# Top-16 cross attention: a one-input mask on VectorE, the product on GpSimd, the division after the value matmuls

### What is the reference?

```python
scores = jnp.einsum('bqhd,bkhd->bhqk', q, k) / jnp.sqrt(jnp.float32(D)).astype(h.dtype)
top_s, top_i = jax.lax.top_k(scores, TOPK)          # TOPK = 16, H = 16 heads, D = 8
attn = jax.nn.softmax(top_s, axis=-1)
v_bh = jnp.transpose(v, (0, 2, 1, 3))
vg = jnp.take_along_axis(v_bh[:, :, None, :, :], top_i[..., None], axis=3)
o = jnp.einsum('bhqk,bhqkd->bqhd', attn, vg).reshape(B, L, C)
return o @ w_co + b_co
...
def _ln(x):
    m = x32.mean(-1, keepdims=True)
    v = jnp.mean((x32 - m) ** 2, axis=-1, keepdims=True)
    return ((x32 - m) * jax.lax.rsqrt(v + EPS)).astype(x.dtype)
```

### What was edited?

VectorE's `select` becomes a compare with one input, for 8 heads at once, in place in `Sb` (a mask of ones and zeros); it no longer waits for the exponential. GpSimd's product now takes the mask instead of the reciprocal (`keep_top`). The reciprocal is widened from 16 heads to 128 channels by GpSimd (`widen`), turned by TensorE into the same PSUM bank as the unnormalised output, copied out with it by ScalarE, and GpSimd multiplies the two (`divide`). The value bias goes through `w_co` once, in the set-up, into the bias of the gated output. Because GpSimd now reads `Sb`, the last step of each `top16` waits for the product of the sequence before. `top16(i2, 1, 0)` moves behind `softmax_sum(i2, 0)`. In the layer norms `(x - mean) * rstd` replaces `x * rstd + (-mean * rstd)`, one small GpSimd instruction less for each.

```diff
-            def norm_top(pair, b, c):
+            def keep_top(pair, b, c):
                 h = 4 * c
+                pool.wait_ge(E_ok, after(pair, 8, 4 * b + c + 1))
+                pool.wait_ge(sel_ok, after(pair, 4, 2 * b + c // 2 + 1))
+                pool.wait_ge(pe_pcT, after(pair - 1, 8, 4 * b + c + 1))
+                g.tensor_tensor(P[:, b, h:h + 4, :], E_[:, h:h + 4, :], Sb[:, h:h + 4, :], ALU.mult).then_inc(P_ok, 1)
+
+            def widen(pair, b):
                 pool.wait_ge(rc_ok, after(pair, 2, b + 1))
-                pool.wait_ge(sel_ok, after(pair, 8, 4 * b + c + 1))
-                pool.wait_ge(pe_pcT, after(pair - 1, 8, 4 * b + c + 1))
-                g.tensor_tensor(P[:, b, h:h + 4, :], E_[:, h:h + 4, :],
-                                rc[:, h:h + 4, None].to_broadcast([L, 4, LC]), ALU.mult).then_inc(P_ok, 1)
+                if b == 0:
+                    pool.wait_ge(pe_o2, after(pair - 1, 2))
+                else:
+                    pool.wait_ge(pe_o2, after(pair, 2, 1))
+                pool.sem_inc(passed, 1)
+                g.tensor_copy(rcw[:, :, :], rc[:, :, None].to_broadcast([L, NH, D])).then_inc(rcw_ok, 1)
+
+            def divide(pair, b):
+                pool.wait_ge(ocu_ok, after(pair, 2, b + 1))
+                pool.wait_ge(pe_y2, after(pair - 1, 1))
+                g.tensor_tensor(ocT[:, b, :], ocu[:, b, 0, :], ocu[:, b, 1, :], ALU.mult).then_inc(ocT_ok, 1)
...
                 if 3 in live:
-                    norm_top(i3, 0, 0)
+                    widen(i3, 0)
+                    keep_top(i3, 0, 0)
...
-                    norm_top(i3, 1, 0)
-                    norm_top(i3, 1, 1)
-                    norm_top(i3, 1, 2)
-                    norm_top(i3, 1, 3)
+                    keep_top(i3, 1, 0)
+                    keep_top(i3, 1, 1)
+                    widen(i3, 1)
+                    divide(i3, 0)
+                    keep_top(i3, 1, 2)
+                    keep_top(i3, 1, 3)
...
                 if 2 in live:
                     shift(i2, 0, 1)
+                if 3 in live:
+                    divide(i3, 1)
...
+                if b == 0:
+                    dve.wait_ge(P_ok, after(pair - 1, 8, 4 + c + 1))
+                else:
+                    dve.wait_ge(P_ok, after(pair, 8, c + 1))
                 for h in hs:
                     dve.wait_ge(max2_ok, after(pair, 2 * NH, b * NH + h + 1))
                     dve.sem_inc(passed, 1)
                     v.match_replace(Sb[:, h, :], top[:, b, h, 8:16], S1[:, h % 4, :], GONE).then_inc(rep2_ok, 1)
 
-            def select(pair, b, c):
-
-                h = 4 * c
-                dve.wait_ge(rep2_ok, after(pair, 2 * NH, b * NH + h + 4))
-                dve.wait_ge(E_ok, after(pair, 8, 4 * b + c + 1))
-                v.scalar_tensor_tensor(E_[:, h:h + 4, :], Sb[:, h:h + 4, :], GONE / 2, E_[:, h:h + 4, :],
-                                       ALU.is_lt, ALU.mult).then_inc(sel_ok, 1)
+            def select(pair, b, q):
+
+                h = 8 * q
+                dve.wait_ge(rep2_ok, after(pair, 2 * NH, b * NH + h + 8))
+                v.tensor_scalar(Sb[:, h:h + 8, :], Sb[:, h:h + 8, :], GONE / 2, None, ALU.is_lt).then_inc(sel_ok, 1)
...
                     select(i2, 0, 0)
                     top16(i2, 0, 3)
                     select(i2, 0, 1)
-                    top16(i2, 1, 0)
                 if 0 in live:
                     prototypes_max(i)
                 if 1 in live:
@@ -816,6 +828,7 @@
                     prototypes_sum(i)
                 if 2 in live:
                     softmax_sum(i2, 0)
+                    top16(i2, 1, 0)
                 if 1 in live:
                     window_shift(i1, 1)
...
             def oc_copy(j, b):
                 act.wait_ge(pe_o2, after(j, 2, b + 1))
-                a.activation(ocT[:, b, :], bank(OC_BANK[b], C, 0, L), ACT.Identity, bias=col("b_kv", 1)) \
-                    .then_inc(ocT_ok, 1)
+                act.wait_ge(ocT_ok, after(j - 1, 2, b + 1))
+                a.copy(ocu[:, b, :, :], two(bank(OC_BANK[b], C, 0, 2 * L))).then_inc(ocu_ok, 1)
...
-                r.then_inc(pe_o2, 1)
+                pe.wait_ge(rcw_ok, after(j, 2, b + 1))
+                back_to(bank(OC_BANK[b], C, L, 2 * L), rcw[:, :, :].rearrange("p h d -> p (h d)")).then_inc(pe_o2, 1)
```

More of the change, by code:

```diff
@@ L84, in pixart_layers_kernel @@
         modb = sb("modb", C, NM - NBK, 2)
-        bso = sb("bso", C, 1)
+        bso, bco = sb("bso", C, 1), sb("bco", C, 1)
         x0 = sb("x0", L, 2, C)
         c0 = sb("c0", LC, 2, C)
-        st0, mv0, ln0 = sb("st0", L, 2, 6), sb("mv0", L, 2, 2), sb("ln0", L, 4, 2)
+        st0, mv0, ln0 = sb("st0", L, 2, 6), sb("mv0", L, 2, 2), sb("ln0", L, 3, 2)
         z0 = sb("z0", L, 2, C)
@@ L112, in pixart_layers_kernel @@
         zb = sb("zb", L, 2, C)
-        t0, t1, t2, dl = sb("t0", L, 2, C), sb("t1", L, 2, C), sb("t2", L, 2, C), sb("dl", L, 2, C)
+        t0, t2, dl = sb("t0", L, 2, C), sb("t2", L, 2, C), sb("dl", L, 2, C)
         x1 = sb("x1", L, 2, C)
-        st1, mv1, ln1 = sb("st1", L, 2, 6), sb("mv1", L, 2, 2), sb("ln1", L, 4, 2)
+        st1, mv1, ln1 = sb("st1", L, 2, 6), sb("mv1", L, 2, 2), sb("ln1", L, 3, 2)
         z1 = sb("z1", L, 2, C)
@@ L130, in pixart_layers_kernel @@
         xA, xM, xB = sb("xA", L, 2, C), sb("xM", L, 2, C), sb("xB", L, 2, C)
-        st2, mv2, ln2 = sb("st2", L, 2, 6), sb("mv2", L, 2, 2), sb("ln2", L, 4, 2)
+        st2, mv2, ln2 = sb("st2", L, 2, 6), sb("mv2", L, 2, 2), sb("ln2", L, 3, 2)
         z2 = sb("z2", L, 2, C)
@@ L151, in pixart_layers_kernel @@
         pcT = sb("pcT", LC, NH, L)
+        ocu = sb("ocu", C, 2, 2, L)
         ocT = sb("ocT", C, 2, L)
+        rcw = sb("rcw", L, NH, D)
         y2T = sb("y2T", C, 2, L)
         x3 = sb("x3", L, 2, C)
-        st3, mv3, ln3 = sb("st3", L, 2, 6), sb("mv3", L, 2, 2), sb("ln3", L, 4, 2)
+        st3, mv3, ln3 = sb("st3", L, 2, 6), sb("mv3", L, 2, 2), sb("ln3", L, 3, 2)
         z3 = sb("z3", L, 2, C)
@@ L226, in pixart_layers_kernel @@
         u_ok, m1_ok, d1_ok = sems("u_ok m1_ok d1_ok")
-        sel_ok, = sems("sel_ok")
+        sel_ok, ocu_ok, rcw_ok = sems("sel_ok ocu_ok rcw_ok")
         max1_ok, rep1_ok, max2_ok, rep2_ok = sems("max1_ok rep1_ok max2_ok rep2_ok")
@@ L431, in normalise @@
                 g.tensor_tensor(ln[:, 1, :], mv[:, :, 0], minus[0:L, :], ALU.mult).then_inc(ln_ok, 1)
-                pool.wait_ge(ln_ok, after(pair, 4, 1))
+                pool.wait_ge(ln_ok, after(pair, 3, 1))
                 g.tensor_tensor(ln[:, 2, :], ln[:, 0, :], mhalf[0:L, :], ALU.pow).then_inc(ln_ok, 1)
-                pool.wait_ge(ln_ok, after(pair, 4, 3))
-                g.tensor_tensor(ln[:, 3, :], ln[:, 1, :], ln[:, 2, :], ALU.mult).then_inc(ln_ok, 1)
-                pool.wait_ge(ln_ok, after(pair, 4))
+                pool.wait_ge(ln_ok, after(pair, 3))
                 pool.sem_inc(passed, 1)
                 for b in range(2):
-                    g.tensor_scalar(z[:, b, :], x[:, b, :], ln[:, 2, b:b + 1], ln[:, 3, b:b + 1], ALU.mult, ALU.add) \
+                    g.tensor_scalar(z[:, b, :], x[:, b, :], ln[:, 1, b:b + 1], ln[:, 2, b:b + 1], ALU.add, ALU.mult) \
                         .then_inc(z_ok, 1)
@@ L511, in body @@
                 if 3 in live:
-                    norm_top(i3, 0, 1)
-                    norm_top(i3, 0, 2)
+                    keep_top(i3, 0, 1)
+                    keep_top(i3, 0, 2)
                     shift(i3, 1, 1)
                     shift(i3, 1, 2)
-                    norm_top(i3, 0, 3)
+                    keep_top(i3, 0, 3)
                     shift(i3, 1, 3)
@@ L597, in conditions @@
                 v.tensor_tensor(bso[:, :], bank(4, C, 511, 512), col("b_so"), ALU.add).then_inc(su_dve, 1)
-                dve.wait_ge(su_dve, 5)
-                for n, b in ((1, bso[:, 0:1]), (2, col("b_co")), (3, col("b_m2"))):
+                v.tensor_tensor(bco[:, :], bank(4, C, 510, 511), col("b_co"), ALU.add).then_inc(su_dve, 1)
+                dve.wait_ge(su_dve, 6)
+                for n, b in ((1, bso[:, 0:1]), (2, bco[:, 0:1]), (3, col("b_m2"))):
                     t = 3 * (n - 1)
@@ L651, in softmax_sum @@
                 if b == 0:
-                    dve.wait_ge(P_ok, after(pair - 1, 8))
+                    dve.wait_ge(rcw_ok, after(pair - 1, 2))
                 else:
-                    dve.wait_ge(P_ok, after(pair, 8, 4))
+                    dve.wait_ge(rcw_ok, after(pair, 2, 1))
                 v.reciprocal(rc[:, :], lc[:, :]).then_inc(rc_ok, 1)
@@ L665, in experts @@
                 dve.wait_ge(t0_ok, after(i, 2, b + 1))
-                add(1, t0, t1).then_inc(t1_ok, 1)
+                add(1, t0, t0).then_inc(t1_ok, 1)
                 dve.wait_ge(t1_ok, after(i, 2, b + 1))
-                add(2, t1, t2).then_inc(t2_ok, 1)
+                add(2, t0, t2).then_inc(t2_ok, 1)
             def residual(i):
@@ L757, in body @@
                 if 3 in live:
```

(11 more changed lines are left out.)

### What does the profiler show before the change?

How to read it: one execution, slowest core, us unless ns; L and a number is a source line. 1 busy time by engine, 2 the same in 40 slices (tenths; PEclk the granted TensorE clock), 3 DMA queues, 4 the chain that set the end, 5 groups by cost and what they waited for, 6 DMA issues and landing times. The chain is left out here.

```text
span 540.2 us, 13328 instructions
## 1 busy us (share of the span) xinstructions
PE 426.4 (79%) x3497; PEld 297.5 (55%) x3497; DVE 408.9 (76%) x2038; ACT 342.4 (63%) x800; POOL 259.6 (48%) x428
## 2 busy tenths in 40 slices
PE   2685669759899978988998799889998984766346
PEld 2564527436756765666566656565667543534234
DVE  1323043899989998979898989798999899498900
ACT  0424526548778867967787778777887773566233
POOL 4500200425575566635754575457554563637432
PEclk9759679989999999989999999999999998698568
DMA  7200000101010101010101010101010001000000
GB/s 248 69 1 20 6 11 14 30 22 29 2 32 21 38 2 33 23 34 1 32 21 35 1 31 21 36 1 30 21 36 12 5 21 36 19 2 20 1 2 10
DMA packets 21417, 13.88 MB, mean 26 GB/s; under 512 B 6228, under 2 KB 20874, under 8 KB 21354
## 3 DMA queue, kind: packets, MB, share of 16 engines
q1 hardware_dynamic: 17650, 9.22, 6.6%
q10 hardware_dynamic: 3112, 1.97, 1.3%
q0 software_dynamic: 592, 2.03, 1.0%
HBM read 6.06 MB, written 1.05 MB: 13 GB/s over the span
## 5 line engine op out<-in xcount | busy, mean ns | idle before, releaser
L467 POOL TENSOR_TENSOR E_<-S,top 128x480 f32<-128x480 f32 x64 | 63.8, 1002 | 76.1 <-DVE top L624 75.8
L486 POOL TENSOR_TENSOR P<-E_,rc 128x480 f32<-128x480 f32 x64 | 66.8, 1059 | 20.4 <-DVE E_ L643 13.2
L624 DVE MAX8 top<-S 128x8 f32<-128x120 f32 x256 | 53.4, 270 | 16.2 <-ACT S L938 16.0
L636 DVE MATCH_REPLACE8 Sb<-top,S 128x120 f32<-128x120 f32 x256 | 65.5, 267 | 0.0
L628 DVE MATCH_REPLACE8 S<-top,S 128x120 f32<-128x120 f32 x256 | 65.5, 266 | 0.0
L1195 PE MATMUL ps<-kbdc,qcT 128*128 128x480 f32 x128 | 59.6, 575 | 0.7 <-ACT qcT L1040 0.7
L632 DVE MAX8 top<-S 128x8 f32<-128x120 f32 x256 | 53.0, 268 | 0.0
L1198 PE MATMUL ps<-ident,P 128*120 128x128 f32 x256 | 42.4, 299 | 11.7 <-POOL P L486 11.2
L1198 PEld LDWEIGHTS ps<-ident,P 128*120 128x120 f32 x256 | 32.4, 150 | 27.4 <-issue 16.0
L1195 PE MATMUL ps<-kbd,q1T 128*64 128x512 f32 x128 | 37.2, 685 | 11.7 <-issue 11.5
L430 POOL TENSOR_SCALAR ln<-mv 128x2 f32<-128x2 f32 x32 | 9.0, 281 | 74.3 <-issue 68.1
(11 more groups left out here) (206 smaller groups left out, 1048.3 us busy)
## 6 DMA issues: line engine op xcount, KB each, us to landing
kbd<-k1T SPq DMA_DIRECT2D x128, 8.0 KB
kbdc<-kcT SPq DMA_DIRECT2D x128, 7.5 KB
ew<-in_L_xcond_e_w ACTq DMA_DIRECT2D x1, 1152.0 KB
xM<-xA SPq DMA_DIRECT2D x8, 128.0 KB, 2.1
xB<-xM SPq DMA_DIRECT2D x8, 128.0 KB
c<-in_ctx SPq DMA_DIRECT2D x8, 120.0 KB, 2.2
vcM<-vcA SPq DMA_DIRECT2D x8, 120.0 KB, 2.9
vcB<-vcM SPq DMA_DIRECT2D x8, 120.0 KB, 2.5
```

The costliest lines, as they stand in the source:

```text
L467: g.tensor_tensor(E_[:, h:h + 4, :], S[:, b, h:h + 4, :], top[:, b, h:h + 4, 0:1].to_broadcast([L, 4, LC]), ALU.subtract) \
L486: g.tensor_tensor(P[:, b, h:h + 4, :], E_[:, h:h + 4, :], rc[:, h:h + 4, None].to_broadcast([L, 4, LC]), ALU.mult).then_inc(P_ok, 1)
L624: v.max(top[:, b, h, 0:8], S[:, b, h, :]).then_inc(max1_ok, 1)
L636: v.match_replace(Sb[:, h, :], top[:, b, h, 8:16], S1[:, h % 4, :], GONE).then_inc(rep2_ok, 1)
```

### What were the times without the change?

| | before |
|---|---|
| time, median of 3 (lowest to highest) | 542.05 us (540.58 to 543.01) |
| span of the profiled execution | 540.2 us |
| PE busy | 426.4 us (79%), 3497 matmuls |
| VectorE (DVE) busy | 408.9 us (76%), 2038 instructions |
| ScalarE (ACT) busy | 342.4 us (63%), 800 instructions |
| GpSimd (POOL) busy | 259.6 us (48%), 428 instructions |
| DMA | 13.88 MB, mean 26 GB/s |

### What happened to the run time?

Run time went up by 6.0%.

The changed kernel takes 575.49 us (median of 4, 574.46 to 577.03) against 542.53 us for the kernel before in the same runs: a ratio of 1.0596, 95% interval 1.0559 to 1.0634. It is 33 us slower, where 530 us had been forecast, with a range up to 544 us.

The account below looks back on a forecast made before the run. VectorE was taken to set the pace, TensorE next; 44.1 us of selects become 20 us of compares, saving 24 us, of which half counts: 542 less 12 gives 530 us, range 518 to 544 us.

Parts of the forecast that it names:

- The price of the compare: On VectorE, 32 one-input compares over 960 elements: about 0.48 ns an element, 0.62 us each, 20 us in all.
- VectorE sets the pace: With all four stages at work, VectorE is the busiest engine: 29.7 us of 32, against TensorE's 28.5.
- half of the 24 us: Of the 24 us taken off VectorE, only half shortens the kernel: 542 less 12 gives 530 us.
- That group then fills the waits behind it: The moved top16 group fills VectorE's waits behind the prototypes' maximum, before which it waits 17.5 us in total for TensorE.
- It has the room: GpSimd, busy 18.2 us of 32, can take 32 more small instructions, at no more than 25 us.
- the 64 products: GpSimd's 64 products stay at about 1.06 us each.
- the 32 small instructions: GpSimd gains 32 small instructions of at most 779 ns, 25 us, less a small instruction out of each layer norm.
- The time on the other side: Moved group waits 3 to 4 us for GpSimd's first product in 8 passes: near 549 us; slower by over 0.5%: 0.13.

### Why was the prediction wrong?

**The main cause.** Two places in fixed orders of work cost the 33 us by which the changed kernel is slower (575.49 against 542.53 us), not any engine's amount of work. The one is that a group of top-16 steps on VectorE was moved from ahead of the prototypes' maximum to directly ahead of `window_shift(i1, 1)`; the other is that GpSimd's second division stands behind a shift that waits for VectorE. With the group back in its old place (a mask buffer of 20 heads in place of 16 allows it), the division ahead of the shift, and every part of the mask and of the division kept, the kernel takes 541.98 us, the time before (ratio 1.0000, interval 0.9971 to 1.0029). It takes that time because two small terms cancel there: the mask's gain of 7.6 us and 7.4 us that the division still costs. The two places, measured in the changed kernel:

| | second division behind the shift | second division ahead of it |
|---|---|---|
| top16 group moved | 575.5 us (the change) | 564.9 us |
| top16 group in its old place | 559.9 us | 542.0 us |

Undoing the move is worth 15.6 us alone and 22.9 us with the division repaired; exchanging the division is worth 10.6 us alone and 17.9 us with the move undone. Each repair is worth 7 us more when the other is made.

**The price of the compare was nearly right.** About 20 us were forecast for the 32 compares, 0.62 us each, from one-input instructions of 16 and 256 elements. A compare took 0.65 us when GpSimd left it alone and up to 1.22 us when not; all took 23.9 us, 0.767 us each, and replaced 44.1 us of selects.

**"VectorE sets the pace" held less than it seemed.** The forecast counted on half of the 24 us that VectorE would save. The mask without the division and without the move took 534.55 us, 1.3% under the kernel before. Even that is 7.6 us of the 20 saved: three steady passes of the loop, from one sum of the router to the next, took 55.9, 54.2 and 55.7 us in it and 55.7, 54.8 and 54.9 us before, so the gain fell in the passes that fill and empty the pipeline. In the steady passes VectorE was busy for about a microsecond less (48.7 against 49.8 us in the one compared), and the three together were no shorter (165.8 against 165.4 us), with TensorE's clock at 1.2 GHz for 3.4 us more: there VectorE's amount of work did not set the pace by itself.

**"That group then fills the waits behind it" was the step that failed.** The prediction saw VectorE waiting for TensorE before the prototypes' maximum, a wait that it would now reach earlier, and took the moved group of top-16 steps for filler. It never asked who waits for what the group now stands before. `window_shift(i1, 1)`, VectorE's subtraction of the row maxima in the window attention, comes directly after it, TensorE's next transposes need that, and the router's matmuls stand behind those. In its old place the group was the filler: VectorE did it while TensorE still made the prototypes' scores. Counted from the end of those scores, the result of that shift was ready 6.1 us later in the old kernel and 9.0 us later in the changed one. With the move alone in the old kernel the time was 567.65 us against 542.19, 25 us for an instruction order; TensorE idled 1.76 and 3.11 us at the turn that the trace was read at, and from within the second idle time on the granted clock was 0.51 for 6.8 us, about the 1.2 GHz level, where the old kernel had one idle time of 1.89 us and kept 1.00. At another turn the old kernel's clock fell too, for 3.4 us; from 180 to 440 us of the span it was at 1.2 GHz for 3.4 us there, and for 27.3 us both with the move alone and in the changed kernel. How much of the 25 us is the clock and how much the wait itself was not separated. An estimate of the most that the clock can have taken in that stretch is half of the 24 us more at half rate, 12 us, had TensorE worked through all of it. The Trainium skill, "TensorE: Matmul & The Clock Gate", Part 1, says that the array's clock is gated to half unless the engine has been busy of late; the trace agrees: in the changed kernel the level is 0.50 for 6.8 us from within such an idle time on.

**"It has the room" was said of GpSimd and was true of its sum only.** GpSimd's busy time rose from 259.6 to 273.7 us, 48% of the span both times. Its terms were off both ways: the 64 products, kept at 1.06 us in the forecast, took 1.21 us each, 9.4 us more in all, and the 32 small instructions, put at no more than 25 us, took 13.0 us. But an engine takes its instructions in their order, and the division put it into the chain from the values to the output projection. The second division was ready to run, stood behind a shift that waited 1.65 us for VectorE, and TensorE waited 1.69 us for it in each steady pass, 13.8 us over 8 passes. In the kernel before, ScalarE wrote that operand straight from PSUM and TensorE waited 1.0 us in all. With the division alone in the old kernel (the new layer norms came with it) the time was 560.92 us.

**The time on the other side was set by the wrong wait.** The rival named was that the moved group waits 3 to 4 us in each pass for GpSimd's first product, 549 us. The change forced the move for that reason, but no idle time stands before those steps of VectorE (0.0 us in the profile); the cost lay with those behind it.

**A small part is a shared resource.** In the changed kernel VectorE's sum of two SBUF tiles for the residual took 1.18 us where it had taken 0.67, and the 2-element negation 0.51 where it had taken 0.30. The timeline of the changed kernel shows how such an instruction and GpSimd meet:

```profile
286.27 1.58 POOL L457 TENSOR_TENSOR u<-u,sa 128x256 f32<-128x256 f32 x2 [4.34 <-ACT u L943]
...
287.19 1.18 DVE L665 TENSOR_SCALAR Sb<-Sb 128x960 f32<-128x960 f32 x1
...
287.81 1.03 POOL L478 TENSOR_TENSOR tops<-top 128x256 f32<-128x256 f32 x1
```

GpSimd's pair ends at 287.85, the compare at 288.37, 0.52 us later; it takes 0.65 us when it is alone. GpSimd's next instruction, 0.61 us when alone, ends at 288.84, 0.47 us behind the compare. The ends lie as if the three had taken turns. The Trainium skill, "SBUF — State Buffer", section "SBUF: two separate sides", says that the port pair which VectorE and GpSimd share is an exclusive lock for a whole instruction and not a split of bandwidth, and that of VectorE's instructions only those with two inputs in SBUF or in a mode that uses both ports meet it. This trace agrees: a MATCH_REPLACE8 beside the same product of GpSimd, at 286.89, took its usual 0.27 us. What such meetings cost is bounded by the mask alone, which has these stretches (0.75 us a compare, 1.12 us for the residual's sum) and is faster than the kernel before.

**What stays open.** The division still costs 7.4 us with both repairs made (541.98 against 534.55 us without it). Its widening and first product stand between GpSimd's products of `P`, ahead of a layer norm; no run put that apart from TensorE's transposes and the wider copies. The new form of the layer norms is in every changed kernel but the one with the move alone, and the shared tile `t0` in every one with 20 places; neither was run by itself, so the 7.6 us of the mask and the 7.4 us of the division hold with them.

### What carries over to other kernels?

In a software pipeline with a fixed order on each engine, an instruction that becomes cheaper is worth little until its place is checked, and an instruction that moves is priced by the chain that stands behind it and not by its own time: here one group of sixteen steps, 3.5 us long and moved by a few places, cost 25 us. Before work goes to an engine with a low busy share, look at what the instruction ahead of it in that engine's order waits for; the place just after a wait for another engine is a poor one for anything that a third engine needs. And when a shared buffer forces an order, a few more rows of that buffer (here 4 heads, 25% of one tile) may cost less than the order.

### What did the runs show of the hardware?

- TensorE's granted clock falls to the 1.2 GHz level behind an idle time of about two microseconds in the middle of a loop in which TensorE is otherwise 88% busy, but not each time. With idle times of 1.91 and 2.95 us close together it fell within the second and stayed low for 6.8 us. With one idle time it held at two turns of the kernel before (1.89 and 2.17 us) and fell for 3.4 us at another (1.87 us); with the division alone it fell for 3.4 us at three turns (2.22, 1.91 and 2.04 us). A delay on VectorE can so be paid for twice.
- GpSimd's product of 480 elements took 0.99 us with a spread operand and no neighbour (mean 1.06), and 1.20 us with two full tiles (mean 1.21); 9.4 us over 64 products.
- A 2-element instruction of VectorE that reads and writes SBUF, 0.17 us at its fastest, took 0.65 us when GpSimd was in a product, as much as a compare of 960 elements takes alone.
